# One add moved from VectorE to GpSimd in a windowed-attention block, with two padded q tiles and another order of ScalarE's q copies

## The chip, the cores and the metric

The kernel runs on the 8 cores of one Trainium2 chip; each core takes two of the sixteen images and the cores exchange nothing. The metric is the device time in microseconds of the slowest core, as the median of several runs. A profile records one execution; its rows below are of the slowest core of that execution (core 5) where nothing else is said.

## What is computed

One block of a vision network on x of 16 x 256 x 40 x 40, in float32: attention within windows of 14 x 14, a projection, a residual and a normalization, then an MLP of 256 to 2048 to 256 with a second residual and normalization. The attention is cascaded over four heads: the features that a head returns are added to the input of the next.

```python
for i in range(NH):                      # 4 heads, one after the other
    if i > 0:
        feat = feat + chunks[i]
    qkv = _conv1x1(feat, Wqkv[i], bqkv[i])
    q, k, v = jnp.split(qkv, [KEY_DIM, 2 * KEY_DIM], axis=1)
    q = depthwise_conv_5x5(q, Wdw[i]) + bdw[i]          # per channel, padded by 2
    attn = jnp.einsum('bcn,bcm->bnm', q, k) * SCALE + bias[i]
    attn = jax.nn.softmax(attn, axis=-1)
    feat = jnp.einsum('bdm,bnm->bdn', v, attn)
    feats.append(feat)
out = _conv1x1(jax.nn.relu(concat(feats)), Wproj, bproj)
x = layernorm(src + out)
return layernorm(x + fc2(gelu(fc1(x))))
```

The 5 x 5 depthwise convolution of q is the part that the change is about: 25 taps, each a product of a shifted q with one weight per channel, and their sum.

## The kernel before

A core has nine pairs of windows, in three groups of three pairs. A **turn** is one head of one group: 12 turns, in an order that goes round the groups, so that a head of a group has two other turns between it and the next head of the same group. A turn has six **units** (half a pair each). The loop of each engine goes over **steps**, one unit per step: the exponentials of unit s, the transposes of s-1, the second matmul of s-2 and so on. Into the steps of one turn the front of the next is woven: `front_of(s)` gives the next turn t and a step number k from -2 to 3. `Q_AT` = -2 is the step of the q copies. The q product of that turn (`q_product`, L530) stands on TensorE at the end of the step before; there it waits, among others, for `next_feat` of VectorE (L979), and `scores` (L568) of a later unit stand behind it.

The 25 taps of a turn are shared out. From turn 1 on VectorE takes 15 of them from a padded q in PSUM (`conv_taps`, L907 to L913): seven in step k=-1, four at k=0, four at k=1, in two chains that alternate between the tiles `conv[0]` and `conv[1]`; the last tap but one goes to `q_total` in PSUM. ScalarE multiplies five taps (`tap_product`, L764) into `tap_act`, and GpSimd takes five of its own and adds all ten up in `conv_pool` (L1136 to L1144), from a padded q in SBUF, `qpad`. In step k=3 VectorE joins the sums in `q_split`: one add of the second chain (L920), one of GpSimd's sum (L923), then the split into a high and a low part (L927, L929). SP then stacks q with three transfers (`stack_q`), and the scores of the next turn wait for them.

ScalarE runs the exponentials of the step first and then the two copies of q out of TensorE's product: into PSUM (L746, which VectorE's first tap waits for) and into `qpad` (L750, which GpSimd waits for). The copy into `qpad` waits until GpSimd is done with the turn before, as there is one `qpad`.

GpSimd also splits the weights of the projection and the MLP, 17 pieces of 128 x 512, into high and low parts (`split_piece`, L1150 and L1152): two pieces behind the taps of each of the first nine turns. SP loads a piece a turn ahead into one of four stage tiles. In the last turn GpSimd splits the first projection input (L1157, L1159), and behind it stands `rsqrt` of the first normalization (L1166). The MLP follows from about 197 us on; its GpSimd work is L1191.

Each engine has its own queue in program order; engines wait for each other with semaphores that are written out by hand.

Of the kernel before, what the change touches and what calls it, by code (L numbers as in the profile page):

```python
# [17 lines left out]
ALU = mybir.AluOpType  # L18
# [78 lines left out]
POOL_TAPS = 2, 5  # L97
Q_SPLIT_AT = 3

# [14 lines left out]
class Turn:  # L114


    def __init__(self, t):
        self.t, self.g, self.head = t, t % GROUPS, t // GROUPS
        self.units0, self.pairs0, self.chunks0 = UPT * t, GROUP * t, CHUNKS * t
        self.last = self.head == HEADS - 1  # L120
        self.taps_by, self.pool_taps = TAPS_BY[t > 0], POOL_TAPS[t > 0]
        self.dve_taps = max(self.taps_by.values())
        assert self.dve_taps + self.pool_taps + ACT_TAPS == TAPS

        self.conv_steps = self.dve_taps + 2
# [92 lines left out]
def build(nc, xa, relu_d, xrs, wqkv, bias, w1t, w2t, wpt, vec, ident_in, outs):  # L218
    ctx = ExitStack()
    with ctx:  # L220
# [26 lines left out]
        qpad = sb("qpad", [P, PADW, PADW])  # L247
        conv = [sb(f"conv{b}", [P, N]) for b in range(2)]
        conv_pool, tap = sb("conv_pool", [P, N]), sb("tap", [P, N])
# [42 lines left out]
        tsum = sb("tsum1", [P, TM]), relu[0][:, :, :].rearrange("p a n -> p (a n)")  # L292
# [24 lines left out]
        s_stage = [sem(f"weights_staged{b}") for b in range(4)]  # L317
# [33 lines left out]
        def tap_of(k):  # L351
            return qpad[:, k // 5:k // 5 + WR, k % 5:k % 5 + WR]
# [18 lines left out]
        stage = [t[:, 0:PIECE] for t in (*z, r, sq)]  # L371
# [5 lines left out]
        PER_TURN = -(-len(pieces) // (TURNS - 3))  # L377

        @block.sync
        def _(sp):  # L380
# [86 lines left out]
            for n in range(PER_TURN):  # L467
                load_piece(n)
            for t in ALL_TURNS:
                if t.t == TURNS - 1:  # L470

                    store_last(0)
                    for i in range(HEADS - 1):
                        await_(s_rf[GROUPS * i], 32)
                    await_(s_rl[0], 32)
                    load_proj(0)
                    store_last(1)
                block_k(t)
                stack_q(t)
# [6 lines left out]
                for n in range(PER_TURN * (t.t + 1), min(PER_TURN * (t.t + 2), len(pieces))):  # L486
                    load_piece(n)
                if t.t == 0:
                    residual(0)
# [28 lines left out]
        def _(pe):  # L518
# [25 lines left out]
            def v_product(t, n):  # L544
# [188 lines left out]
        def _(act):  # L733
# [5 lines left out]

            def copy_q(t):  # L740
                act.wait_ge(p_q, t.t + 1)
# [3 lines left out]
                src = win(front[:, 0:N])  # L745
                act.activation(padded(2 * QROW + 2), src, ACT.Identity, bias=col("bq", t.head)).then_inc(a_qp, 1)  # L746
                if t.t >= 1:

                    act.wait_ge(g_conv, t.pool0())
                act.activation(qpad[:, 2:2 + WR, 2:2 + WR], src, ACT.Identity, bias=col("bq", t.head)).then_inc(a_q, 1)  # L750

            def tap_product(t, n):
# [11 lines left out]
                act.activation(win(tap_act[n % 2][:, :]), tap_of(k), ACT.Copy, scale=col("dw", t.head * TAPS + k)).then_inc(a_tap, 1)  # L764
# [109 lines left out]
        def _(dve):  # L874
# [3 lines left out]
            dve.memset(qpad[:, :, :], 0.0).then_inc(s_set, 1)  # L878
# [17 lines left out]
            def conv_taps(t, a, b):  # L896
# [5 lines left out]
                for k in range(a, b):  # L902
# [7 lines left out]
                    else:  # L910

                        to = q_total if k == t.dve_taps - 2 else out
# [3 lines left out]
            def q_split(t):  # L916
# [152 lines left out]
            for s in range(FIRST_STEP, LAST_STEP):  # L1069
# [15 lines left out]
                for part in LN0_VEC.get(s, ()):  # L1085
                    if part == "add0":

                        dve.wait_ge(g_split, len(pieces))
# [25 lines left out]
        def _(pool):  # L1114
# [8 lines left out]
            def conv_taps(t):  # L1123
# [5 lines left out]
                else:  # L1129

                    pool.wait_ge(v_conv, t.conv0())
                for kind, n in t.pool_order:
                    if kind == "own":
                        k = t.dve_taps + n
                        out, w = tap if n else conv_pool, col("dw", t.head * TAPS + k)
                        pool.tensor_tensor(win(out[:, :]), tap_of(k), w.unsqueeze(2).broadcast_to([P, WR, WR]), ALU.mult).then_inc(g_conv, 1)  # L1136
                        if n:
                            pool.wait_ge(g_conv, done + t.added_by("own", n) - 1)
                            pool.tensor_tensor(conv_pool[:, :], conv_pool[:, :], tap[:, :], ALU.add).then_inc(g_conv, 1)
                    else:  # L1140
# [3 lines left out]
                        pool.tensor_tensor(conv_pool[:, :], conv_pool[:, :], tap_act[n % 2][:, :], ALU.add).then_inc(g_conv, 1)  # L1144
# [27 lines left out]
            for t in ALL_TURNS:  # L1172
# [3 lines left out]
                for n in range(PER_TURN * t.t, min(PER_TURN * (t.t + 1), len(pieces))):  # L1176
# [124 lines left out]
```

## Time and profile before

| | us |
|---|---|
| three runs | 531.47, 534.29, 533.71 (median 533.71) |
| the profiled execution's own time | 531.86 |
| its span on the slowest core (core 5) | 530.0 |
| spans of the eight cores | 524.6 to 530.0 |
| TensorE busy in the span | 478.9 (90%) |
| VectorE, ScalarE, GpSimd busy | 322.0, 298.2, 291.0 |

A busy time is the time in which an engine had an instruction; a duration in a timeline can overlap the next instruction's, so the distance from one start to the next (the pitch) can be shorter than the duration. What stands in brackets behind an instruction is the idle time of its engine ahead of it, and what ended it. Ends of TensorE instructions are modelled.

### The profile page before, as it was taken

What the parts mean: (1) busy time and instruction counts of PE and PEld (TensorE: products, weight loads), DVE (VectorE), ACT (ScalarE), POOL (GpSimd) and SP (SyncE); (2) the same over time, 40 slices, a digit from 0 to 9 for tenths busy, and PEclk for the clock granted to TensorE, in tenths of its full rate; (3) what the DMA queues carried; (4) which work ended last, traced back from release to release, by engine and by line L of the source; (5) the groups of instructions that cost most, each with busy time, mean ns of one, the idle gap of its engine ahead of it and who ended that gap; (6) DMA issues with size and microseconds to landing.
All of it is one profiled execution on the core that took longest, in us unless ns stands there. A gap on an engine that the chain in (4) does not pass through costs nothing.

```text
span 530.0 us, 8978 instructions; the slowest of 8 cores (524.6 to 530.0 us)
## 1 busy us (share of the span) xinstructions
PE 478.9 (90%) x2868; PEld 415.9 (78%) x2868; DVE 322.0 (61%) x865; ACT 298.2 (56%) x625; POOL 291.0 (55%) x360
## 2 busy tenths in 40 slices
PE   4588888888789879999999999999999999999981
PEld 3488777777678779998888888888888888888981
DVE  8889999998799782364344536444743564252443
ACT  4479889898789664543544354435434443544540
POOL 5888888886555214554455454546453644454541
PEclk9689999999899999999999999999999999999995
DMA  8645454554223513011002101110200020001010
GB/s 206 155 110 117 108 151 119 106 118 99 49 70 78 137 41 78 1 40 41 0 2 69 40 0 40 39 40 1 74 5 24 1 61 1 0 1 39 2 41 22
DMA packets 33676, 30.85 MB, mean 58 GB/s; under 512 B 5499, under 2 KB 27899, under 8 KB 33629
## 3 DMA queue, kind: packets, MB, share of 16 engines
q1 hardware_dynamic: 33629, 30.27, 22.8%
q8 instruction: 23, 0.38, 0.3%
q14 instruction: 24, 0.20, 0.1%
HBM read 16.15 MB, written 6.89 MB: 43 GB/s over the span
## 4 chain that ended last, share of the span: by engine, by line
PE 70%; DVE 15%; DMA 4%; ACT 4%; issue 3%; SPq 1%; POOL 1%; DVEq 0%; ACTq 0%
PE bank L678 27%; PE bank L691 26%; DVE conv L913 5%; PE bank L629 3%; DVE nscore L955 3%; PE bank L598 3%; DMA room<-room 3%; PE bank L530 2%; PE bank L655 2%; PE bank L568 2%; ACT prob L795 2%; PE bank L581 1%; PE bank L658 1%; DVE room L940 1%; SPq L452 1%
## 5 line engine op out<-in xcount | busy, mean ns | idle before, releaser
L1191 POOL TENSOR_TENSOR room<-x_in,h_hi 128x504 fp32r<-128x504 f32 (+2 forms) x112 | 140.3, 1253 | 158.2 <-ACT x_in L841 81.2
L838 ACT ACTIVATE h_hi<-bank,vecs 128x504 fp32r<-128x504 f32 (+2 forms) x112 | 72.1, 644 | 172.9 <-PE bank L678 172.8
L691 PE MATMUL bank<-h_hi,w2h 128*128 128x504 f32 (+2 forms) x224 | 82.9, 370 | 0.1
L691 PE MATMUL bank<-room,w2h 128*128 128x504 f32 (+2 forms) x224 | 82.9, 370 | 0.0
L691 PE MATMUL bank<-h_hi,w2l 128*128 128x504 f32 (+2 forms) x224 | 82.8, 370 | 0.0
L841 ACT ACTIVATE x_in<-bank,vecs 128x504 f32<-128x504 f32 (+2 forms) x112 | 71.2, 636 | 0.0
L598 PE MATMUL bank<-vt,probt 98*98 98x98 f32 x576 | 62.8, 253 | 0.0
L795 ACT ACTIVATE prob<-nscore,nmax 98x196 f32<-98x196 f32 x144 | 57.9, 453 | 4.0 <-DVE nmax L955 3.0
L678 PE MATMUL bank<-room,w1h 128*128 128x504 f32 x192 | 59.9, 393 | 0.0
L598 PEld LDWEIGHTS bank<-vt,probt 98*98 98x98 f32 x576 | 56.8, 170 | 0.0
L568 PE MATMUL bank<-room 128*98 128x392 f32 x72 | 31.3, 435 | 27.2 <-DVE nmax L955 17.0
L913 DVE SCALAR_TENSOR_TENSOR conv<-bank,vecs,conv 128x196 f32<-128x196 f32 x147 | 52.4, 414 | 0.0
L955 DVE CUSTOM_DVE_ANT_0 nscore<-bank,nbias 98x196 f32<-98x196 f32 x144 | 45.9, 356 | 9.9 <-PE bank L568 8.4
L678 PE MATMUL bank<-z_hi,w1h 128*128 128x504 f32 (+2 forms) x128 | 46.8, 366 | 1.2 <-DVE z_lo L1065 1.1
L691 PEld LDWEIGHTS bank<-h_hi,w2h 128*128 128x128 f32 x224 | 42.1, 188 | 6.9 <-issue 0.3
L691 PEld LDWEIGHTS bank<-room,w2h 128*128 128x128 f32 x224 | 42.1, 188 | 6.6
L691 PEld LDWEIGHTS bank<-h_hi,w2l 128*128 128x128 f32 x224 | 42.1, 188 | 6.4
L678 PE MATMUL bank<-z_lo,w1h 128*128 128x504 f32 (+2 forms) x128 | 46.0, 359 | 0.0
L678 PE MATMUL bank<-z_hi,w1l 128*128 128x504 f32 (+2 forms) x128 | 45.8, 358 | 0.0
L1144 POOL TENSOR_TENSOR conv_pool<-conv_pool,tap_act 128x196 f32<-128x196 f32 x60 | 36.0, 601 | 12.5 <-ACT tap_act L764 4.4
L678 PEld LDWEIGHTS bank<-room,w1h 128*128 128x128 f32 x192 | 35.5, 188 | 6.7
L568 PEld LDWEIGHTS bank<-room 128*98 128x98 f32 x72 | 12.1, 168 | 36.0 <-DVE nmax L955 23.5
(122 smaller groups left out, 926.0 us busy)
## 6 DMA issues: line engine op xcount, KB each, us to landing
x_in<-in_xa SPq DMA_DIRECT2D x12, 294.0 KB, 3.9
room<-room SPq DMA_DIRECT2D x24, 147.0 KB, 2.5
room<-room SPq DMA_DIRECT2D x36, 98.0 KB, 2.0
relu_d<-relu SPq DMA_DIRECT2D x18, 147.0 KB, 3.5
proj_in<-relu_d SPq DMA_DIRECT2D x9, 168.0 KB, 2.8
y<-in_xr SPq DMA_DIRECT2D x9, 168.0 KB, 2.9
out<-r SPq DMA_DIRECT2D x9, 168.0 KB, 2.4
y<-in_xr SPq DMA_DIRECT2D x6, 196.0 KB, 3.0
```

The source lines that it names most:

```text
L568: pe.matmul(sc[0:HALF, 0:2 * N], q_stack[t.t % 2][:, p, HALF * half:HALF * half + HALF], k_blocks[t.t % 2][:, :, p, :], start=True, stop=T ...
L598: mm = pe.matmul(mix[pair % 2][0:HALF, to:to + MOVED], probt[unit % 2][:, h, HALF * n:HALF * (n + 1)], v_flat[t.t % 3][:, v:v + MOVED], st ...
L629: mm = pe.matmul(proj_bank(p, c)[:, 0:T], w[:, kk, c * P:(c + 1) * P], x, start=n == 0, stop=n == 3 * KT - 1)
L678: mm = pe.matmul(hid[f % 2][:, 0:T], w[:, k, f * P:(f + 1) * P], x[:, k, :], start=n == 0, stop=n == 3 * KT - 1)
L691: mm = pe.matmul(acc[c][:, 0:T], w[:, f, c * P:(c + 1) * P], x[:, (p * FB + f) % HRING, 0:T], start=f == 0 and n == 0, stop=f == FB - 1 an ...
L795: e = act.activation(prob[b][:, m, :], nscore[b][:, m, :], ACT.Exp, bias=nmax[b][:, m:m + 1], scale=-1.0)
L838: act.activation(h_hi[:, b % HRING, 0:T], hid[f % 2][:, 0:T], ACT.Gelu, bias=col("b1", f)).then_inc(a_g, 1)
L841: act.activation(h_f[b % 3][:, 0:T], hid[f % 2][:, 0:T], ACT.Gelu, bias=col("b1", f)).then_inc(a_g, 1)
L913: ins = dve.scalar_tensor_tensor(win(to), tap_in_psum(k), w, win(out), ALU.mult, ALU.add)
L955: ins = dve.tensor_tensor_reduce(nscore[b][:, h, :], sc[0:HALF, N * h:N * h + N], nbias[:, t.head, u % 2, :], 1.0, BIG, ALU.add, ALU.min, ...
L1144: pool.tensor_tensor(conv_pool[:, :], conv_pool[:, :], tap_act[n % 2][:, :], ALU.add).then_inc(g_conv, 1)
L1191: pool.tensor_tensor(h_lo[:, b % HRING, 0:T], h_f[b % 3][:, 0:T], h_hi[:, b % HRING, 0:T].bitcast(F32), ALU.subtract).then_inc(g_hl, 1)
```

## The change

- From turn 1 on (`joined`) GpSimd adds VectorE's second chain (`conv[1]`, complete after VectorE's last tap but one) to its own sum, as its last add of the turn. The last tap but one therefore stays in `conv[1]`, and `q_split` has one add of two tiles in SBUF (first chain and GpSimd's sum) into `q_total` in place of two adds.
- `qpad` and `conv_pool` are doubled and alternate from turn to turn.
- ScalarE's copy into `qpad` is a step of its own, `copy_q_pool`, issued ahead of the exponentials of the step `Q_AT`; the copy into PSUM stays behind them. TensorE's `v_product` now waits for the copy into PSUM, which comes last.
- The stage tiles are three (`z[1]`, `r`, `sq2`) in place of four, and the 17 pieces are spread over the turns as 3, 2, nine times 1, and 3 (`PIECES_AT`) in place of two a turn. The wait for all splits ahead of the first residual add goes, as no stage tile is written there any more.
- `conv` and `tap` become parts of one tile, `conv_room`, which the first normalization uses again later.

```diff
+PIECES_AT = [3, 2] + [1] * (TURNS - 3) + [3]
...
+        self.joined = t > 0
+        self.conv_steps = self.dve_taps + (1 if self.joined else 2)
...
+        self.pool_order += [("vector", 0)] if self.joined else []
...
-        qpad = sb("qpad", [P, PADW, PADW])
+        qpad = sb("qpad", [P, 2, PADW, PADW])
...
-        stage = [t[:, 0:PIECE] for t in (*z, r, sq)]
+        stage = [t[:, 0:PIECE] for t in (z[1], r, sq2)]
...
                 if n == 0:
-                    pe.wait_ge(a_q, t.t + 1)
+                    pe.wait_ge(a_qp, t.t + 1)
...
+            def copy_q_pool(t):
+                act.wait_ge(p_q, t.t + 1)
+                if t.t >= 2:
+                    act.wait_ge(g_conv, ALL_TURNS[t.t - 1].pool0())
+                act.activation(qpad[:, t.t % 2, 2:2 + WR, 2:2 + WR], win(front[:, 0:N]), ACT.Identity, bias=col("bq", t.head)).then_inc(a_q, 1)
+
             def copy_q(t):
-                act.wait_ge(p_q, t.t + 1)
                 if t.t >= 1:
                     act.wait_ge(v_qs, 2 * t.t)
-                src = win(front[:, 0:N])
-                act.activation(padded(2 * QROW + 2), src, ACT.Identity, bias=col("bq", t.head)).then_inc(a_qp, 1)
-                if t.t >= 1:
-                    act.wait_ge(g_conv, t.pool0())
-                act.activation(qpad[:, 2:2 + WR, 2:2 + WR], src, ACT.Identity, bias=col("bq", t.head)).then_inc(a_q, 1)
+                act.activation(padded(2 * QROW + 2), win(front[:, 0:N]), ACT.Identity, bias=col("bq", t.head)).then_inc(a_qp, 1)
...
             for s in range(FIRST_STEP, LAST_STEP):
                 t, k = front_of(s)
+                if t and k == Q_AT:
+                    copy_q_pool(t)
                 if 0 <= s < UNITS:
                     exps(s)
                 if t and k == Q_AT:
...
-                dve.tensor_tensor(q_total, q_total, rest, ALU.add).then_inc(v_conv, 1)
-                dve.wait_ge(v_conv, done + 1)
-                dve.wait_ge(g_conv, t.pool_end())
-                dve.tensor_tensor(q_total, q_total, conv_pool[:, :], ALU.add).then_inc(v_conv, 1)
+                if t.joined:
+                    dve.wait_ge(g_conv, t.pool_end())
+                    dve.tensor_tensor(q_total, rest, conv_pool[t.t % 2][:, :], ALU.add).then_inc(v_conv, 1)
...
-                else:
-                    pool.wait_ge(v_conv, t.conv0())
+                elif t.t >= 2:
+                    pool.wait_ge(v_conv, ALL_TURNS[t.t - 1].conv0())
...
+                    elif kind == "vector":
+                        pool.wait_ge(v_conv, t.conv0() + t.dve_taps - 1)
+                        pool.wait_ge(g_conv, done + t.added_by("vector", 0) - 1)
+                        pool.tensor_tensor(conv_pool[t.t % 2][:, :], conv_pool[t.t % 2][:, :], conv[t.dve_taps % 2][:, :], ALU.add).then_inc(g_conv, 1)
...
-                for n in range(PER_TURN * t.t, min(PER_TURN * (t.t + 1), len(pieces))):
+                for n in range(sum(PIECES_AT[:t.t]), sum(PIECES_AT[:t.t + 1])):
                     split_piece(n)
```

## Rows read from the trace of the kernel before

**Rows 1.** Windows of core 5: length, then busy us of each engine (instructions), clock, DMA.

```profile
33.00:73.00 40.00, 34.44 (x305) 30.81 (x303) 38.18 (x156) 36.07 (x92) 33.73 (x54) 1.00 0.48 115
```

**Rows 2.** Timeline of VectorE, one turn: start, duration, what, [idle before, releaser].

```profile
85.29 0.37 DVE L920 TENSOR_TENSOR bank<-bank,conv 128x196 f32<-128x196 f32 x1
85.69 0.37 DVE L923 TENSOR_TENSOR bank<-bank,conv_pool 128x196 f32<-128x196 f32 x1
...
86.77 0.41 DVE L979 SCALAR_TENSOR_TENSOR x_in<-bank,vecs,x_in 128x196 f32<-128x196 f32 x1
...
88.91 0.36 DVE L955 CUSTOM_DVE_ANT_0 nscore<-bank,nbias 98x196 f32<-98x196 f32 x1 [0.62 <-PE bank L568]
...
89.48 0.48 DVE L907 TENSOR_SCALAR conv<-bank,vecs 128x196 f32<-128x196 f32 x1
...
99.47 0.37 DVE L920 TENSOR_TENSOR bank<-bank,conv 128x196 f32<-128x196 f32 x1
```

**Rows 3.** Timeline of TensorE, the same turn.

```profile
83.99 0.42 PE L568 MATMUL bank<-room 128*98 128x392 f32 x1 [0.43 <-DVE nmax L955]
...
87.28 1.23 PE L530 MATMUL bank<-x_in,wq 128*128 128x196 f32 x6
88.22 0.48 PE L568 MATMUL bank<-room 128*98 128x392 f32 x1
```

**Rows 4.** Timeline of ScalarE, the same turn and a step ahead of it.

```profile
79.83 0.80 ACT L795 ACTIVATE prob<-nscore,nmax 98x196 f32<-98x196 f32 x2
80.52 0.60 ACT L785 ACTIVATE vt<-bank 98x512 f32<-98x512 f32 x1
...
87.78 0.81 ACT L795 ACTIVATE prob<-nscore,nmax 98x196 f32<-98x196 f32 x2
88.56 0.40 ACT L746 ACTIVATE bank<-bank,vecs 128x196 f32<-128x196 f32 x1
88.88 0.42 ACT L750 ACTIVATE qpad<-bank,vecs 128x196 f32<-128x196 f32 x1
```

**Rows 5.** Timeline of GpSimd, the same turn.

```profile
89.38 0.51 POOL L1136 TENSOR_TENSOR conv_pool<-qpad,vecs 128x196 f32<-128x196 f32 x1 [1.28 <-ACT qpad L750]
...
98.21 0.62 POOL L1150 TENSOR_SCALAR w2h<-z 128x512 fp32r<-128x512 f32 x1
98.91 1.28 POOL L1152 TENSOR_TENSOR w2l<-z,w2h 128x512 fp32r<-128x512 f32 x1
```

**Rows 6.** Timelines of the start: ScalarE and VectorE, then GpSimd and VectorE.

```profile
7.16 0.40 ACT L746 ACTIVATE bank<-bank,vecs 128x196 f32<-128x196 f32 x1 [4.94 <-PE bank L530]
...
7.67 0.48 DVE L907 TENSOR_SCALAR conv<-bank,vecs 128x196 f32<-128x196 f32 x1 [1.15 <-ACT bank L746]
...
19.15 0.51 POOL L1136 TENSOR_TENSOR conv_pool<-qpad,vecs 128x196 f32<-128x196 f32 x1
...
28.04 0.36 DVE L920 TENSOR_TENSOR bank<-bank,conv 128x196 f32<-128x196 f32 x1
```

**Rows 7.** Cores: span and mean granted clock of two of the eight.

```profile
core 5: 530.0 us, clock 0.969
core 6: 525.9 us, clock 0.976
```

**Rows 8.** Timeline of TensorE: two first scores of a turn that wait for stacked q.

```profile
120.08 0.42 PE L568 MATMUL bank<-room 128*98 128x392 f32 x1 [1.94 <-DMA room<-room]
...
135.67 0.65 PE L568 MATMUL bank<-room 128*98 128x392 f32 x1 [2.54 <-DMA room<-room]
```

**Rows 9.** Timelines: VectorE's L1042 alone, then beside a GpSimd op in the MLP.

```profile
187.51 0.57 DVE L1042 TENSOR_TENSOR tsum<-sq 128x392 f32<-128x392 f32 x1 [0.43 <-ACT sq L829]
...
260.15 0.94 DVE L1042 TENSOR_TENSOR relu<-sq 128x392 f32<-128x392 f32 x1 [2.19 <-ACT sq L829]
...
259.38 1.29 POOL L1191 TENSOR_TENSOR room<-x_in,h_hi 128x504 fp32r<-128x504 f32 x1 [1.91 <-PE bank L691]
```

**Rows 10.** Timeline of GpSimd behind the last turn: its rsqrt.

```profile
189.55 1.03 POOL L1166 TENSOR_TENSOR rcol<-vcol,small 98x4 f32<-98x4 f32 x1 [11.69 <-DVE vcol L1045]
```

More of the change, by code:

```diff
@@ L246, in build @@
         x_in = [sb(f"x_in{g}", [P, GROUP, N]) for g in range(GROUPS)]
-        qpad = sb("qpad", [P, PADW, PADW])
-        conv = [sb(f"conv{b}", [P, N]) for b in range(2)]
-        conv_pool, tap = sb("conv_pool", [P, N]), sb("tap", [P, N])
+        qpad = sb("qpad", [P, 2, PADW, PADW])
+        conv_room = sb("conv_room", [P, 3 * N])
+        conv = [conv_room[:, N * b:N * (b + 1)] for b in range(2)]
+        conv_pool, tap = [sb(f"conv_pool{b}", [P, N]) for b in range(2)], conv_room[:, 2 * N:3 * N]
         tap_act = [sb(f"tap_act{b}", [P, N]) for b in range(2)]
@@ L316, in build @@
         s_gate, v_gate = sem("sync_waited"), sem("vector_waited")
-        s_stage = [sem(f"weights_staged{b}") for b in range(4)]
+        s_stage = [sem(f"weights_staged{b}") for b in range(3)]
         g_split_hi, g_split = sem("weights_hi_done"), sem("weights_split")
@@ L349, in win, with tap_of @@
             return ap.rearrange("p (a b) -> p a b", a=WR)
-        def tap_of(k):
-            return qpad[:, k // 5:k // 5 + WR, k % 5:k % 5 + WR]
+        def tap_of(t, k):
+            return qpad[:, t.t % 2, k // 5:k // 5 + WR, k % 5:k % 5 + WR]
         def padded(a):
@@ L376, in build @@
                 pieces.append((src[:, c:c + PIECE], fl[0][:, c:c + PIECE], fl[1][:, c:c + PIECE]))
-        PER_TURN = -(-len(pieces) // (TURNS - 3))
+        assert sum(PIECES_AT) == len(pieces)
         @block.sync
@@ L466, in _ @@
             load_x(2, 0)
-            for n in range(PER_TURN):
+            for n in range(PIECES_AT[0]):
                 load_piece(n)
@@ L485, in _ @@
                     load_x(t.g, t.head + 1)
-                for n in range(PER_TURN * (t.t + 1), min(PER_TURN * (t.t + 2), len(pieces))):
+                for n in range(sum(PIECES_AT[:t.t + 1]), sum(PIECES_AT[:t.t + 2])):
                     load_piece(n)
@@ L877, in _ @@
             dve.memset(ones[:, :], 1.0).then_inc(s_set, 1)
-            dve.memset(qpad[:, :, :], 0.0).then_inc(s_set, 1)
+            dve.memset(qpad[:, :, :, :], 0.0).then_inc(s_set, 1)
             dve.memset(qps[:, :], 0.0).then_inc(s_set, 1)
@@ L910, in conv_taps @@
                     else:
-                        to = q_total if k == t.dve_taps - 2 else out
+                        to = q_total if k == t.dve_taps - 2 and not t.joined else out
                         ins = dve.scalar_tensor_tensor(win(to), tap_in_psum(k), w, win(out), ALU.mult, ALU.add)
@@ L919, in q_split @@
                 dve.wait_ge(v_conv, done)
-                dve.tensor_tensor(q_total, q_total, rest, ALU.add).then_inc(v_conv, 1)
-                dve.wait_ge(v_conv, done + 1)
-                dve.wait_ge(g_conv, t.pool_end())
-                dve.tensor_tensor(q_total, q_total, conv_pool[:, :], ALU.add).then_inc(v_conv, 1)
+                if t.joined:
+                    dve.wait_ge(g_conv, t.pool_end())
+                    dve.tensor_tensor(q_total, rest, conv_pool[t.t % 2][:, :], ALU.add).then_inc(v_conv, 1)
+                else:
+                    dve.tensor_tensor(q_total, q_total, rest, ALU.add).then_inc(v_conv, 1)
+                    dve.wait_ge(v_conv, done + 1)
+                    dve.wait_ge(g_conv, t.pool_end())
+                    dve.tensor_tensor(q_total, q_total, conv_pool[t.t % 2][:, :], ALU.add).then_inc(v_conv, 1)
                 dve.wait_ge(v_conv, t.conv0() + t.conv_steps)
@@ L1086, in _ @@
                     if part == "add0":
-                        dve.wait_ge(g_split, len(pieces))
                         add_proj(0, 0)
@@ L1143, in conv_taps @@
                         pool.wait_ge(g_conv, done + t.added_by("act", n) - 1)
-                        pool.tensor_tensor(conv_pool[:, :], conv_pool[:, :], tap_act[n % 2][:, :], ALU.add).then_inc(g_conv, 1)
+                        pool.tensor_tensor(conv_pool[t.t % 2][:, :], conv_pool[t.t % 2][:, :], tap_act[n % 2][:, :], ALU.add).then_inc(g_conv, 1)
             def split_piece(n):
```

11 lines of the change are left out of this document (5 added, 6 removed).

## The prediction

> **What bounds the kernel now.** I read the page first: TensorE is busy for 90% of the span, but the second half (the MLP) is almost all TensorE, and the change touches only the first 175 us, where twelve turns of attention run. There the slices give VectorE nine tenths, and the windows view puts it at 38.18 us of 40 between 33 and 73 us [rows 1]. So an instruction taken off VectorE looks like time. To see whether it is, I laid the timelines of the engines beside each other for one turn, with T the start of its q product (T = 87.28) [rows 2 to 5]. The reader is to see three things.
>
> First, VectorE is idle in one place of the turn. It ends its read of step k=4 and then waits 0.62 us for a score matmul that stands behind the q product on TensorE [rows 2, 3]. That stretch of TensorE begins with the scores at 83.99, which wait for VectorE's read of step k=2, and runs without a real gap through the product (87.28) to the scores at 88.22. VectorE's q_split (L920 at 85.29, and the three steps behind it) lies inside this stretch, so it has cover of 0.62 us. Its only other way into the path is next_feat (L979 at 86.77, done at 87.18), which the product also waits for; TensorE comes free at about the same time, so hardly 0.1 us is to be had there.
>
> Second, from the first tap (L907 at 89.48 = T+2.20) to L920 at 99.47 VectorE runs with hardly a gap: 9.99 us. Whatever delays the first tap delays the whole turn.
>
> Third, ScalarE starts the q copy L746 at 88.56 = T+1.28, which is the modelled end of the product (87.28 + 1.23 = 88.51) and 0.05 more. The exponentials ahead of it (L795 at 87.78) need no q product; they fill the time in which ScalarE would wait for it [rows 3, 4]. The copy into PSUM (done 88.96) is ready 0.52 us before the first tap wants it.
>
> **The change, part by part.**
>
> *The removed VectorE add.* L920 and L923 lie 0.40 us apart (85.29 to 85.69, durations 0.37), so one add less in each of 11 turns is 4.4 us of VectorE time. By the first point it falls into the 0.62 us wait, which becomes about 1.0 us: I count 0 for an ordinary turn (bounds 0 and 0.1 a turn through next_feat). What is left, an add of two SBUF tiles, I price as L920, 0.37 us.
>
> *ScalarE's order.* The copy into qpad now goes ahead of the exponentials and must wait for the q product. It can start when L746 does now, T+1.28; the 0.78 us from 87.78 on, in which the exponentials run today, stand empty. Then come, at the pitches of the rows: 0.32 us for the copy (88.56 to 88.88), 0.69 for the two exponentials (79.83 to 80.52, a place where the next one follows at once), 0.40 for the copy into PSUM [rows 4]: done at T+2.69. VectorE's tap follows a ScalarE copy by 0.11 us in turn 0 (7.56 to 7.67) [rows 6], so T+2.80 in place of T+2.20: **0.60 us more** a turn (no time at all for the semaphore would give 0.49; full durations in place of pitches, 0.42 + 0.81 + 0.40, give 0.82). What is queued behind the waiting copy: the exponentials, the PSUM copy, a tap product and a copy of probabilities, all some 0.5 us later; TensorE wants those only after 90.8, so only the first tap hurts. It has no cover, since everything behind it on VectorE is dense. Turns 2 to 11 have exponentials in this step: 10 x 0.60 = **+6.0** (bounds 4.9 and 8.2). Turn 0 has none; its PSUM copy goes behind the other by one pitch, and its tap (L907 at 7.67) waited for exactly that: **+0.3**.
>
> *GpSimd.* One more add a turn, 0.74 us at the pitch of its dependent adds. GpSimd starts 0.32 us sooner (its wait for qpad, 1.28 us in the row, ends a copy sooner) and has time from its last add to the next start [rows 5]; an ordinary turn takes it 8.83 us today (89.38 to 98.21), 9.6 then, and a piece 2 us, of some 14. The second qpad and sum take a wait from ScalarE and one from GpSimd that no long idle time shows: 0. Pieces of weights go from two a turn for nine turns to 3, 2, nine times 1, and 3. The third piece in turn 0 (0.70 + 1.28 us [rows 5]) moves GpSimd's turn 1 from 19.15 to about 21.1, and with the added add its sum is ready at about 30.6, where VectorE wants it at 28.04 [rows 6]. That is up to 2.5 us, but TensorE, the saved add and idle time of a start not yet dense take most of it: I take **+0.5** (bounds 0 and 2.5). SP now waits with pieces 3 and 4 for splits of turn 0 that are done by then; ahead of it are no loads that anyone needs sooner: 0. Three pieces before turn 11 stand in the DMA queue ahead of the stores of the last relus, and their splits lie before GpSimd's rsqrt, which waits 11.69 us today, so 5.9 us fit [rows 10]; VectorE's own work of the first normalization may meet them (the lock, below). For both I take **+0.6** (bounds 0 and 1.8).
>
> *Late transfers.* The profiled time comes from core 5, 4.1 us longer than core 6 [rows 7]. In two of its turns the first score waits long for the stacked q, 1.94 and 2.54 us on TensorE [rows 8]. In the changed kernel q_split ends 0.40 us sooner against T and the taps 0.60 later, so such a transfer has 1.0 us more before VectorE needs it: **-2.0** on the slowest core (two turns; bounds 0, and -4.1 if core 5 becomes like core 6).
>
> *Sum.* 0.3 + 0.5 + 6.0 + 0.6 - 2.0 = +5.4. Against the profiled execution's own time (531.86: span 530.0 and 1.86 around it) that is 537.3. The median of the runs shown, 533.71, is 1.85 higher, which I put down to more of the late transfers; some of that goes too, so I add 1.2: **538.5**.
>
> **Rivals.**
>
> *The lock (slower still).* The joined add reads two tiles in SBUF; all that VectorE does in a turn today has at most one there beside columns (L907 and L913 read PSUM, L920 PSUM and a sum). The MLP stage shows what such an add does beside GpSimd: L1042 on 392 columns takes 0.57 us alone, and 0.94 when it starts at 260.15 inside a GpSimd op that runs from 259.38 to 260.67 [rows 9]: 0.37 us for 0.52 of remaining time. The joined add falls at T + 12.19 + 0.60 = T+12.8. GpSimd's long split L1152 (1.28 us) begins at T+11.63 today [rows 5], and with -0.32 + 0.74 at T+12.05; if the last ScalarE product, half a microsecond later, paces it, at about T+12.7. In the first case 0.54 us remain and 0.39 are lost, which the saved 0.40 pays for. In the second VectorE either slips in ahead, or meets the whole op and loses 1.28 - 0.15 = 1.13: next_feat and with it the q product come 1.13 - 0.40 = 0.73 us late, in nine turns (2 to 10): 538.5 + 6.6 = 545. It decides from the point at which the add is issued behind the start of L1152. The Trainium skill ("SBUF — State Buffer", section "SBUF: two separate sides") says that the port pair the two engines share is an exclusive lock held for the whole instruction, taken also by a VectorE op with two SBUF inputs against a GpSimd op that reads SBUF; the rows [rows 9] agree. By that rule every turn with a split is exposed; by the rows alone only those with the bad phase.
>
> *The saved add counts (faster).* Place: the stretch from L920 to the next score read. Price: 11 x 0.40 = 4.4 us, so 533.71 - 4.4 + 0.3 = about 529.6. It decides if the tap's wait doesn't open, for which the product would have to end 0.6 us sooner against the taps, and if VectorE and not TensorE ends that stretch. For: the share of 38.18 in 40. Against: the 0.62 us wait for TensorE, and L746 starting as the product ends. The Trainium skill ("Perfetto Trace Analysis", section "Optimizing Scalar/DVE Operations") says that where VectorE is saturated, moving work to GpSimd may make sense; by that sentence alone this rival would be the forecast, and the timeline with its TensorE wait speaks against it.
>
> *Late transfers were most of it (no change).* If the smaller loads in turns 2 to 8 and the added 1.0 us take away all that core 5 lost (-4.1), and the end costs nothing, the sum is 0.3 + 0.5 + 4.9 - 4.1 = +1.6: 535.3, or 533.5 with the 1.85 of the median gone as well. For: core 6 runs without their cost. Against: a core without late turns pays the whole 6.8 and then becomes the slowest: 525.9 + 6.8 + 1.9 = 534.6 before the end's cost.
>
> **How the numbers follow.** Forecast 0.55 (its own range 535 to 541), lock 0.2, late transfers 0.17, faster 0.08. Half a per cent, about what a measurement of this kernel can tell from no change, is 2.7 us: 531.0 to 536.4 is the same. Of the forecast's 0.55 I put 0.08 below 536.4. Slower 0.47 + 0.2 = 0.67, same 0.08 + 0.17 = 0.25, faster 0.08. The range leaves out the faster case and goes from 533.0 (late transfers, with the start's bound of 0) to 545 (lock).
>
> **What would show it.** Right: VectorE's first tap waits for the PSUM copy (L746's successor) in turns 2 to 11, at T+2.8; the q products lie 0.60 us farther apart than now on a core without late transfers; ScalarE idles some 0.85 us for the q product ahead of the exponentials; the read behind the product waits about 1.0 us. Wrong: products as far apart as now, or a first tap that starts at T+2.2. The lock would show as a joined add of 0.8 us or more, or idle time ahead of it, with a GpSimd split beside it. The back of GpSimd's turn 1 would show as a wait of VectorE near 28 to 31 us.

## The result, and the profile after

The changed kernel took 537.41 us in the median of 12 runs (534.32 to 538.25), the kernel before, run beside it, 533.01 (531.41 to 536.64): a ratio of 1.0074, 95% interval 1.0051 to 1.0096. That is slower by 0.7%, 1.1 us from the forecast. The forecast stood on a median of three runs (533.71), where twelve give 533.01: it had put the rise at 4.8 us, and 4.4 were measured. That the sum came so near is partly luck: its parts were off in both directions, and most of that cancelled. The profiled execution took 538.12 us (span 536.2, core 0).

The page of the changed kernel: busy time, share and instructions of each engine.

```profile
PE 480.1 (90%) x2868; PEld 419.1 (78%) x2868; DVE 320.6 (60%) x854; ACT 294.8 (55%) x625; POOL 298.3 (56%) x371
```

The windows view of core 0 for the stretch of [rows 1] (columns as there). VectorE has fallen from 38.18 to 35.72 us of 40, and yet a turn takes longer (14.34 us in place of 14.06, below): the rest of the 40 us stands as idle time ahead of instructions.

```profile
33.00:73.00 40.00, 32.86 (x285) 29.72 (x285) 35.72 (x145) 32.63 (x86) 30.34 (x50) 0.99 0.41 97
```

One turn on core 0 (q product at T = 91.39), VectorE, answering to [rows 2]. L931 is the joined add, L992 next_feat, L968 the score read, L916 the first tap.

```profile
89.59 0.38 DVE L931 TENSOR_TENSOR bank<-conv_room,conv_pool 128x196 f32<-128x196 f32 x1
90.00 0.36 DVE L940 CAST room<-bank 128x196 fp32r<-128x196 f32 x1
...
90.68 0.41 DVE L992 SCALAR_TENSOR_TENSOR x_in<-bank,vecs,x_in 128x196 f32<-128x196 f32 x1
...
92.98 0.36 DVE L968 CUSTOM_DVE_ANT_0 nscore<-bank,nbias 98x196 f32<-98x196 f32 x1 [0.74 <-PE bank L574]
...
94.06 0.48 DVE L916 TENSOR_SCALAR conv_room<-bank,vecs 128x196 f32<-128x196 f32 x1 [0.43 <-ACT bank L757]
```

TensorE in the same turn (L604 the second matmul, L536 the q product, L574 the scores), answering to [rows 3].

```profile
90.70 0.86 PE L604 MATMUL bank<-vt,probt 98*98 98x98 f32 x8
91.39 1.19 PE L536 MATMUL bank<-x_in,wq 128*128 128x196 f32 x6
92.28 0.48 PE L574 MATMUL bank<-room 128*98 128x392 f32 x1
```

ScalarE in the same turn, answering to [rows 4]: the copy into qpad (L751), the exponentials, the copy into PSUM (L757).

```profile
92.62 0.43 ACT L751 ACTIVATE qpad<-bank,vecs 128x196 f32<-128x196 f32 x1 [0.91 <-PE bank L536]
92.94 0.80 ACT L802 ACTIVATE prob<-nscore,nmax 98x196 f32<-98x196 f32 x2
93.64 0.38 ACT L757 ACTIVATE bank<-bank,vecs 128x196 f32<-128x196 f32 x1
```

GpSimd in the same turn, answering to [rows 5]: the added add (L1154), then a weight piece (L1165, L1167), then the first tap of its next turn.

```profile
88.56 0.60 POOL L1154 TENSOR_TENSOR conv_pool<-conv_pool,conv_room 128x196 f32<-128x196 f32 x1
89.14 0.62 POOL L1165 TENSOR_SCALAR w1h<-sq 128x512 fp32r<-128x512 f32 x1
89.84 1.28 POOL L1167 TENSOR_TENSOR w1l<-sq,w1h 128x512 fp32r<-128x512 f32 x1
93.12 0.52 POOL L1147 TENSOR_TENSOR conv_pool<-qpad,vecs 128x196 f32<-128x196 f32 x1 [2.00 <-ACT qpad L751]
```

The reader is to see the first tap: it stands at T+2.67, where it stood at T+2.20, and it waits 0.43 us for the copy into PSUM. But next_feat, 0.71 us ahead of the q product's start, is done at T-0.30, where it was done at T-0.10 [rows 2], and the product now follows the matmul ahead of it after 0.69 us.

The start on core 0, VectorE and GpSimd, answering to [rows 6]: three pieces (first and last shown), GpSimd's turn 1, and the joined add that waits for it.

```profile
15.48 0.62 POOL L1165 TENSOR_SCALAR wph<-z 128x512 fp32r<-128x512 f32 x1 [0.61 <-DMA z<-in_wpt]
...
20.78 1.27 POOL L1167 TENSOR_TENSOR w1l<-sq,w1h 128x512 fp32r<-128x512 f32 x1
22.00 0.51 POOL L1147 TENSOR_TENSOR conv_pool<-qpad,vecs 128x196 f32<-128x196 f32 x1
...
31.03 0.60 POOL L1154 TENSOR_TENSOR conv_pool<-conv_pool,conv_room 128x196 f32<-128x196 f32 x1
31.60 0.62 POOL L1165 TENSOR_SCALAR w1h<-z 128x512 fp32r<-128x512 f32 x1
...
31.74 0.69 DVE L931 TENSOR_TENSOR bank<-conv_room,conv_pool 128x196 f32<-128x196 f32 x1 [2.56 <-POOL conv_pool L1154]
```

The end on core 0, behind the last turn's taps: GpSimd's split of the first projection input (L1172), the first projection on TensorE (L635), and the rsqrt, which answers to [rows 10].

```profile
179.05 0.85 POOL L1172 TENSOR_SCALAR proj_hi<-proj_in 128x784 fp32r<-128x784 f32 x1 [4.16 <-DMA proj_in<-relu_d]
...
181.86 0.69 PE L635 MATMUL bank<-proj_hi,wph 128*128 128x392 f32 x1 [3.40 <-POOL proj_in L1174]
...
196.15 1.03 POOL L1181 TENSOR_TENSOR rcol<-vcol,small 98x4 f32<-98x4 f32 x1 [8.49 <-DVE vcol L1058]
```

The spans, answering to [rows 7]: core 0 is the slowest by what happens at the end, where its projection input came late; core 7 waits 0.61 us for its own and not 4.16.

```profile
core 0: 536.2 us, clock 0.974
...
core 7: 528.0 us, clock 0.975
```

To see by stage where the time went, I read the starts of the twelve q products and of the first matmul of the MLP (fc1) from the TensorE timeline of all cores. The slowest cores are core 5 before and core 0 after. What was predicted is sorted into the stages: an ordinary turn +0.60; start +0.8 and turn 2; late transfers -2.0; end +0.6 and turn 11.

| stage | predicted | slowest core | mean of 8 cores |
|---|---|---|---|
| to q product of turn 3 | +1.4 | 45.10 to 48.37: +3.3 | 45.44 to 47.74: +2.3 |
| turn 3 to turn 11 | +2.8 | 116.49 to 114.73: -1.8 | 113.83 to 115.05: +1.2 |
| turn 11 to first fc1 | +1.2 | 35.45 to 40.55: +5.1 | 35.22 to 36.89: +1.7 |
| sum | +5.4 | 197.04 to 203.65: +6.6 | 194.49 to 199.68: +5.2 |

Behind the first fc1 nothing changes (333.0 us before, 332.6 after).

### The profile page after: what moved, and what is told of

Same layout as the page of the kernel before. It is cut to its first block, busy times and chain, and to the rows that moved or that the text cites. A ratio compares the mean times of both kernels' runs of the same rounds, so it can differ in the third digit from the quotient of the medians.

```text
span 536.2 us, 8988 instructions; the slowest of 8 cores (528.0 to 536.2 us)
## 1 busy us (share of the span) xinstructions
PE 480.1 (90%) x2868; PEld 419.1 (78%) x2868; DVE 320.6 (60%) x854; ACT 294.8 (55%) x625; POOL 298.3 (56%) x371
## 4 chain that ended last, share of the span: by engine, by line
PE 69%; DVE 14%; DMA 4%; ACT 4%; POOL 4%; issue 3%; SPq 1%; DVEq 0%; ACTq 0%; POOLq 0%
PE bank L684 26%; PE bank L697 26%; DVE conv_room L922 5%; PE bank L635 4%; PE bank L604 3%; DVE nscore L968 2%; ACT prob L802 2%; PE bank L661 2%; DMA z<-in_wpt 2%; PE bank L536 2%; PE bank L587 1%; PE bank L574 1%; PE bank L664 1%; DMA proj_in<-relu_d 1%; DVE attended L982 1%
## 5 line engine op out<-in xcount | busy, mean ns | idle before, releaser
L604 PE MATMUL bank<-vt,probt 98*98 98x98 f32 x576 | 63.7, 255 | 0.0
L574 PE MATMUL bank<-room 128*98 128x392 f32 x72 | 31.6, 439 | 30.3 <-DVE nmax L968 23.8
L604 PEld LDWEIGHTS bank<-vt,probt 98*98 98x98 f32 x576 | 57.6, 172 | 0.0
L922 DVE SCALAR_TENSOR_TENSOR conv_room<-bank,vecs,conv_room 128x196 f32<-128x196 f32 x158 | 55.1, 414 | 0.0
L968 DVE CUSTOM_DVE_ANT_0 nscore<-bank,nbias 98x196 f32<-98x196 f32 x144 | 45.9, 356 | 8.6 <-PE bank L574 7.4
L810 ACT ACTIVATE probt<-bank 98x392 f32<-98x392 f32 x72 | 35.4, 492 | 12.8 <-PE bank L587 12.6
L574 PEld LDWEIGHTS bank<-room 128*98 128x98 f32 x72 | 12.2, 169 | 38.6 <-DVE nmax L968 30.4
```

What stands on the lines that cost most here:

```text
L574: pe.matmul(sc[0:HALF, 0:2 * N], q_stack[t.t % 2][:, p, HALF * half:HALF * half + HALF], k_blocks[t.t % 2][:, :, p, :], start=True, stop=T ...
L604: mm = pe.matmul(mix[pair % 2][0:HALF, to:to + MOVED], probt[unit % 2][:, h, HALF * n:HALF * (n + 1)], v_flat[t.t % 3][:, v:v + MOVED], st ...
L810: act.activation(probt[unit % 2][:, :, :].rearrange("p a b -> p (a b)"), tr[unit % 2][0:HALF, 0:2 * N], ACT.Copy).then_inc(a_pt, 1)
L922: ins = dve.scalar_tensor_tensor(win(to), tap_in_psum(k), w, win(out), ALU.mult, ALU.add)
L968: ins = dve.tensor_tensor_reduce(nscore[b][:, h, :], sc[0:HALF, N * h:N * h + N], nbias[:, t.head, u % 2, :], 1.0, BIG, ALU.add, ALU.min, ...
```

## The experiments

Times are the ratio to the kernel before, run beside each, with its 95% interval, and in us that ratio by 533.0. "Turn" is the median distance of q products from turn 3 to turn 11 over the eight cores of the profile, "turn 3" the mean start of that turn's q product, "end" the mean time from the q product of turn 11 to the first fc1 (in brackets the longest). The mean of "turn 3" is sure to some 0.5 us only: changed, end none and loads later start alike and give 47.74, 48.05 and 48.28.

| kernel | ratio (interval) | us | turn | turn 3 | end |
|---|---|---|---|---|---|
| before | 1 | 533.0 | 14.06 | 45.44 | 35.22 (35.45) |
| changed | 1.0074 (1.0051 to 1.0096) | 537.0 | 14.34 | 47.74 | 36.89 (40.55) |
| order back | 1.0018 (0.9996 to 1.0040) | 534.0 | 13.83 | 47.50 | 35.47 (36.29) |
| front two | 1.0035 (1.0015 to 1.0054) | 534.9 | 14.34 | 46.45 | 35.98 (37.11) |
| end none | 1.0040 (1.0024 to 1.0056) | 535.1 | 14.34 | 48.05 | 35.19 (35.41) |
| all three | 0.9942 (0.9918 to 0.9966) | 529.9 | 13.83 | 45.45 | 34.72 (35.12) |
| before, new order | 1.0075 (1.0055 to 1.0095) | 537.0 | 14.58 | 46.75 | 35.78 (35.92) |
| two-input split | 1.0176 (1.0150 to 1.0202) | 542.4 | 14.59 | 49.39 | 38.30 (40.22) |
| all three, single | 0.9953 (0.9934 to 0.9973) | 530.5 | 13.87 | 45.34 | 34.63 (34.67) |
| loads later | 1.0107 (1.0079 to 1.0135) | 538.7 | 14.34 | 48.28 | 38.72 (40.35) |

**Order back.** ScalarE's order of before in the changed kernel.

```diff
-                    pe.wait_ge(a_qp, t.t + 1)
+                    pe.wait_ge(a_q, t.t + 1)
...
-                if t and k == Q_AT:
-                    copy_q_pool(t)
                 if 0 <= s < UNITS:
                     exps(s)
                 if t and k == Q_AT:
                     copy_q(t)
+                    copy_q_pool(t)
```

> The changed kernel with ScalarE's order of before: the copy of q into qpad again behind the exponentials and behind the copy into PSUM; the joined add, the doubled buffers and the 3, 2, 1, ..., 3 pieces stay. Theory (the order is the cost of a turn, less what the saved add gives back): the first tap goes from 2.67 us behind the q product's start back to 2.20, and the distance of q products on an undisturbed core from 14.34 us to 13.87 if the whole 0.47 comes back, at least to 14.06 if TensorE ends the stretch before the product. Over ten turns that is 2.8 to 4.7 us: 532.7 to 534.6, start (third q product near 47.7) and end as in the changed kernel. Rival (the order has cover, the added work of GpSimd or the start and the end carry all of the loss): tap at 2.20, but turns stay at 14.34 and the time at 537.

The turn went to 13.83, 0.51 less. On core 4 of this kernel the tap stands at T+2.15 (T = 88.18), 0.52 earlier than in the changed one, so all that the tap lost was time of the turn. VectorE and TensorE there:

```profile
87.45 0.41 DVE L991 SCALAR_TENSOR_TENSOR x_in<-bank,vecs,x_in 128x196 f32<-128x196 f32 x1
...
88.18 1.19 PE L536 MATMUL bank<-x_in,wq 128*128 128x196 f32 x6
...
90.33 0.48 DVE L915 TENSOR_SCALAR conv_room<-bank,vecs 128x196 f32<-128x196 f32 x1
```

And 13.83 is 0.23 under the turn of before: the saved add is worth that much a turn. With the order back the kernel is level with the one before; the start (47.50) still costs it 2 us. Its time fell by 3.0 us and not by ten times 0.51, in part because late transfers are back: turn 3 to 11 is 1.6 us over eight times 13.83 in the mean of the cores, where the changed kernel has 0.33 over eight times 14.34. Its end is shorter than that of the changed kernel, though its last pieces are the same.

**Front two.** One piece less ahead of GpSimd's turn 1.

```diff
-PIECES_AT = [3, 2] + [1] * (TURNS - 3) + [3]
+PIECES_AT = [2, 2, 2] + [1] * (TURNS - 4) + [3]
```

> The changed kernel with pieces 2, 2, 2, then eight times 1, and 3: one piece less in front of GpSimd's turn 1, nothing else. Theory (the third piece in turn 0 delays GpSimd's turn 1, and VectorE's joined add waits for it): that wait, which ends at 31.7 us on core 0, shrinks by the 2.0 us of a piece at most, the mean start of the q product of turn 3 goes from 47.75 us to 45.8 to 46.5, and the time by 1.2 to 2.0 us, to 535.4 to 536.2. Rival (the added add in turn 1 or the order of ScalarE makes the late start): the q product of turn 3 stays at 47.5 or later and the time at 537.

Turn 3 came 1.3 us sooner, with turns of 14.34 as before the edit: the third piece was that cost. The time fell by 0.4% (the two intervals just touch), somewhat more than expected; the end is shorter too, which this edit doesn't explain.

**End none.** No piece in the last turn.

```diff
-PIECES_AT = [3, 2] + [1] * (TURNS - 3) + [3]
+PIECES_AT = [3, 2, 2, 2, 2] + [1] * 6 + [0]
```

> The changed kernel with pieces 3, 2, 2, 2, 2, then six times 1, and none in the last turn. Theory (three loads ahead of the stores of the last relus, and their splits, make the end longer): the time from the q product of turn 11 to the first fc1, 35.6 to 36.2 us on most cores and 39.4 and 40.6 on two, becomes 35.1 to 35.5 on all, and no core is 4 us late; the slowest core of a run gains 0.5 to 4 us, the median 1 to 3: 534.4 to 536.4. Rival (the late cores are late by their stores and loads alone, as they would be without the pieces): two of eight cores still take 39 us or more, and the median moves by 0.5 at most.

The end is 35.1 to 35.4 us on every core, and the time 0.3% less (the two intervals just touch). So the long ends need the last three pieces; but order back and front two keep these pieces too, and there no core's end is over 37.11, so the pieces don't bring an end of 39 or 40 in every profile. The smaller part of the cost is to be seen on core 2 of the changed kernel, which has no late input and still an end of 36.15: the first add of the normalization (L1045, two SBUF tiles) falls onto GpSimd's last split. Both engines there, changed kernel:

```profile
182.06 1.27 POOL L1167 TENSOR_TENSOR w2l<-r,w2h 128x512 fp32r<-128x512 f32 x1
...
182.22 1.53 DVE L1045 TENSOR_TENSOR conv_room<-y 128x392 f32<-128x392 f32 x1
```

The same add on core 4 without the pieces:

```profile
181.34 0.57 DVE L1045 TENSOR_TENSOR conv_room<-y 128x392 f32<-128x392 f32 x1
```

1.53 less 0.57 is 0.96, and the ends of these two cores differ by 0.98 (36.15 and 35.17). On cores 3, 5, 6 and 7 of the changed kernel the add takes 1.12, 1.43, 1.33 and 1.05 us, which is 0.48 to 0.86 more than alone, and their ends are 0.43 to 0.82 over 35.17, each within 0.05 of what its add lost. On core 4 the add came first and took 0.57; GpSimd's split beside it then took 1.56 us in place of 1.27. Why its end is late as well (35.74) was not found.

**All three.** The order of before, and two pieces in each of the first six turns, one in the next five, none in the last.

```diff
-PIECES_AT = [3, 2] + [1] * (TURNS - 3) + [3]
+PIECES_AT = [2] * 6 + [1] * 5 + [0]
```

> All three at once: ScalarE's order of before, and pieces six times 2, five times 1, none in the last turn; the joined add on GpSimd and VectorE and the doubled buffers stay. Theory (the joined add is worth 0.18 us a turn, the order, the start and the end are what the change pays): turns of 13.87 us, q product of turn 3 near 45.5, end 35.1 to 35.5: 533.0 less 11 x 0.18 is 531.0, and down to 529 if late transfers on the slowest core are hidden by it. Rival (the saved add is worth nothing, since TensorE ends the stretch ahead of the q product): turns of 14.06 and 533. A second rival: with two pieces GpSimd's turn (8.83 + 0.74 + 4 us) is too full for 13.87, the joined add waits for it, and turns 1 to 5 take 14.3 us or more.

This is the version that beats both: 0.58% under the kernel before. What is left of the change in it is the joined add, the doubled buffers, and the three stage tiles with the wait that they made needless. The turn is 13.83 with two pieces as with one, so GpSimd isn't too full. VectorE's wait for GpSimd's turn 1, 2.56 us above on core 0 of the changed kernel, is 0.43 to 0.98 here on seven cores and 2.44 on one. Core 1:

```profile
28.41 0.69 DVE L930 TENSOR_TENSOR bank<-conv_room,conv_pool 128x196 f32<-128x196 f32 x1 [0.54 <-POOL conv_pool L1153]
```

**Before with the new order alone.** `copy_q` is parted into two as in the change.

```diff
-                    pe.wait_ge(a_q, t.t + 1)
+                    pe.wait_ge(a_qp, t.t + 1)
...
                 t, k = front_of(s)
+                if t and k == Q_AT:
+                    copy_q_pool(t)
                 if 0 <= s < UNITS:
                     exps(s)
                 if t and k == Q_AT:
                     copy_q(t)
```

> The kernel before with ScalarE's new order alone: the copy of q into qpad ahead of the step's exponentials, the copy into PSUM behind them; both chains of VectorE, GpSimd's work, the single buffers and the pieces are those of before. Theory (the order costs what the first tap moves, and without the saved add nothing is given back): the tap goes from 2.20 us behind the q product's start to 2.70 to 2.80, the distance of q products from 14.06 to 14.55 to 14.66 us, ten turns make 4.9 to 6.0, some of it back by hidden late transfers: 536.5 to 538. Rival (the order is partly covered, as the changed kernel's 14.34 against 14.06 would say if the saved add were worth nothing): turns of 14.34, 535 to 536.

Turns of 14.58. With this the four corners are there: two adds 14.06 and 14.58, joined add 13.83 and 14.34. The order costs 0.52 and 0.51, the joined add gives 0.23 and 0.24, and neither depends on the other. The corners differ in pieces and buffers as well, but these hardly move a turn: two pieces leave it at 13.83 (all three), single buffers make it 13.87 (below). VectorE on core 2 (T = 88.78): the tap at T+2.71, and the wait of 0.62 for the scores as in [rows 2].

```profile
90.41 0.36 DVE L958 CUSTOM_DVE_ANT_0 nscore<-bank,nbias 98x196 f32<-98x196 f32 x1 [0.62 <-PE bank L568]
...
91.49 0.48 DVE L910 TENSOR_SCALAR conv<-bank,vecs 128x196 f32<-128x196 f32 x1 [0.43 <-ACT bank L751]
```

**Two-input split.** GpSimd's first op of a piece takes longer, to make the joined add meet it.

```diff
-                pool.tensor_scalar(hi, src, 1.0, 0.0, ALU.mult, ALU.add).then_inc(g_split_hi, 1)
+                pool.tensor_tensor(hi, src, ones[:, 0:1].broadcast_to([P, PIECE]), ALU.mult).then_inc(g_split_hi, 1)
```

> The changed kernel with the first of GpSimd's two ops of a weight piece written as a product of two tensors (the weights times a broadcast column of ones, the same result) in place of a product with a constant: GpSimd then takes about 1.28 us for it in place of 0.62, and VectorE's joined add, which today starts 0.47 us into it and takes 0.37, meets it in every turn. Theory (a lock: an add of two SBUF tiles reads only when the GpSimd op beside it has ended; today's adds that start 0.14 into the op take 0.69, those that start 0.47 into it 0.37): the add takes 1.28 - 0.47 + 0.22 = 1.0 us, next_feat ends 0.65 later, of which 0.2 is slack against TensorE, turns go from 14.34 to 14.8 us; with up to 2 us more behind three longer pieces in turn 0 and up to 1 at the end: 542 to 545. Rival (no lock against such an op; the adds that took 0.69 had another cause): adds of 0.37, turns of 14.34, and only the start and the end cost: 538.5 to 540.5.

The op took 1.04 us, not 1.28, so the sizes were off, but the mechanism held: the add starts 0.47 into it and takes 0.78 to 0.80 in place of 0.37, in five to nine of the ten turns of each core; in the others it starts sooner and takes longer, up to 1.12. GpSimd and VectorE on core 0:

```profile
90.86 1.04 POOL L1165 TENSOR_TENSOR w1h<-sq,small 128x512 fp32r<-128x512 f32 x1
...
91.33 0.79 DVE L931 TENSOR_TENSOR bank<-conv_room,conv_pool 128x196 f32<-128x196 f32 x1
```

One rule gives all the durations seen: the add ends 0.22 us behind the end of the GpSimd op that it met, if that is later than its own 0.37. 1.04 - 0.47 + 0.22 = 0.79 here; 0.62 - 0.14 + 0.22 = 0.70 (0.69 at 31.74 above); 0.62 - 0.45 + 0.22 = 0.39 (0.38 at 89.59 above). The add on 392 columns, 0.57 alone, needs 0.42 behind the end: 1.27 - 0.16 + 0.42 = 1.53, and the 0.94 of [rows 9] is 0.52 + 0.42. The Trainium skill ("SBUF — State Buffer", section "SBUF: two separate sides") calls this an exclusive lock for the whole instruction; the runs agree, both for GpSimd's product with a constant and for its ops of two tensors. The turn grew by 0.25 where the add grew by 0.42, since next_feat had slack.

**All three, with single buffers.** One qpad and one conv_pool.

```diff
-                if t.t >= 2:
+                if t.t >= 1:
 
-                    act.wait_ge(g_conv, ALL_TURNS[t.t - 1].pool0())
+                    act.wait_ge(g_conv, t.pool0())
...
-                elif t.t >= 2:
+                else:
 
-                    pool.wait_ge(v_conv, ALL_TURNS[t.t - 1].conv0())
+                    pool.wait_ge(v_conv, t.conv0())
```

> The version with ScalarE's order of before and pieces six times 2, five times 1 and none, but with one padded q and one GpSimd sum in place of two each: ScalarE's copy into qpad waits again for GpSimd's whole last chain, GpSimd's first tap for the last joined add. Theory (the doubled buffers take away waits on which nothing hangs in this order: GpSimd's last add ends 2.2 us ahead of the q product, the joined add 1.4 us ahead): turns of 13.83 and the same time as with two, 529.5 give or take 1. Rival (in the turns that run behind GpSimd, 1 and 2, the second buffer lets ScalarE and GpSimd start earlier): the q product of turn 3 comes 0.5 to 1 us later than 45.45 and the time is 530 to 531.

The intervals overlap (0.9934 to 0.9973 against 0.9918 to 0.9966), turn 3 and the end are the same: no price of the doubled buffers can be told from none, as expected. The turn is 13.87 in place of 13.83, so a gain of 0.04 a turn by the second buffers is not excluded.

**Loads later.** The three last loads behind the load of the projection input.

```diff
+                if t.t < TURNS - 2:
+                    for n in range(sum(PIECES_AT[:t.t + 1]), sum(PIECES_AT[:t.t + 2])):
+                        load_piece(n)
...
                     load_proj(0)
+                    for n in range(sum(PIECES_AT[:t.t]), len(pieces)):
+                        load_piece(n)
                     store_last(1)
```

> The changed kernel with only the issue of the last three weight loads moved: SP gives them to the queue behind the load of the first projection input, in place of ahead of the first store of a last relu. The three pieces, their splits on GpSimd and all else stay. Theory (on the two late cores the loads, which take 6.4 us there and 4.2 on another, hold up the store and the load behind them, so that GpSimd waits 4.16 us for the projection input and TensorE 3.40 for GpSimd): no core waits over 2 us for the projection input, the time from the q product of turn 11 to the first fc1 is 35.6 to 36.5 us on all cores, mean 36.0, and the time falls by 0.5 to 1.5 us, to 536 to 537. Rival (the splits on GpSimd are the cost, by their place ahead of its rsqrt and beside VectorE's normalization): the same 36.9 in the mean, two late cores again or all of them later, since the splits now wait for the loads; 537.4 or more.

My theory missed, and so did the rival: the input is no longer late on most cores (GpSimd waits 0.7 to 1.1 us for it on six, not 4.16, but still 2.4 and 2.9 on cores 3 and 7), and seven ends of eight are 37.4 to 40.4. The loads now stand ahead of the stacked q of the last turn, and its first score waits for that on the other six: 1.0 to 2.0 us on four, 2.81 and 3.29 on cores 2 and 6. TensorE on core 2:

```profile
183.61 0.65 PE L577 MATMUL bank<-room 128*98 128x392 f32 x1 [2.81 <-DMA room<-room]
```

The DMA view of this core from 165 to 195 us: transfers, size of one, median us from issue to landing.

```profile
room<-room SPq DMA_DIRECT2D x2, 147.0 KB, 4.7
room<-room SPq DMA_DIRECT2D x3, 98.0 KB, 3.7
```

Core 0 of the kernel without pieces there has 2.4 and 2.0 us for such transfers. So moving the loads moved most of the wait to what now comes behind them, which fits loads that hold up the queue wherever they stand in the last turn; which transfer held up which was not tried one by one.

## Why the prediction was right and wrong

*What bounds the kernel.* Right for the taps: whatever delays the first one delays the turn, and the 0.52 by which it moved came back as 0.51 when undone. Wrong for the stretch of TensorE behind them, as the removed add shows.

*ScalarE's order, +6.0.* The mechanism was right and the size somewhat off: 0.60 a turn was predicted, 0.51 to 0.52 measured, some 5.2 in ten turns. The tap stood at T+2.67 and not T+2.80, since the qpad copy starts at T+1.23 and not T+1.28, and the tap follows the start of the PSUM copy by 0.42 us, not 0.51 (0.40 + 0.11). Only the second of these belongs to the order: with the new order alone the qpad copy on core 2 starts at T+1.28 and the tap at T+2.71. Turn 0's +0.3 came as priced: the two copies lie 0.32 us apart there (7.74 and 8.06 on core 0). The wait of ScalarE for the product (0.91) was near the 0.85 named; the score read waits 0.74, not 1.0, since part of the saved add went into the turn.

*The removed add, 0.* The step that failed in an ordinary turn: "TensorE comes free at about the same time, so hardly 0.1 us is to be had there". I had taken the modelled end of the matmul ahead of the product for the time at which TensorE is free. In the kernel before that is this row:

```profile
86.40 0.86 PE L598 MATMUL bank<-vt,probt 98*98 98x98 f32 x8
```

Its end is 87.26, and the product starts at 87.28. But in the changed kernel the product follows the same matmul after 0.69 us, not 0.88: the 0.86 overlaps with the next instruction. In turns 4 to 11 of all cores, the product follows such a group of eight after 0.69 or 0.70 us in the changed kernel and after 0.87 to 1.01 in the one before. So the product had waited 0.19 us for next_feat; in the two-input kernel, where next_feat again ends as late (T-0.11), the product again comes 0.91 behind that matmul. And the scores behind the product now follow after 0.89 in place of 0.94. 0.19 + 0.05 is the 0.23 to 0.24 of the four corners: outside my bounds of 0 and 0.1. The rival in which the saved add counts was right in kind, at 0.23 of its 0.40. The sentence of the Trainium skill named for it ("Perfetto Trace Analysis", section "Optimizing Scalar/DVE Operations"), that work may sensibly go from a saturated VectorE to GpSimd, agrees with this case by those 0.23 us a turn.

*GpSimd's turn 1, +0.5 (bounds 0 and 2.5).* The place was right, a wait of VectorE that ends at 31.74 us; the size was not. The third piece cost 1.3 us with the new order and 2.05 with the old one (47.50 less 45.45, where turn 2 has a piece more besides), inside the bounds but two and a half to four times the value taken. My cover, "TensorE, the saved add and idle time of a start not yet dense", took about a third of the piece's 1.98 us at most, and not most of it.

*The end, +0.6 (bounds 0 and 1.8).* Without the pieces the mean end is 1.7 us shorter. Six cores lost 0.4 to 1.0, which on five of them is the lock, one of the two things that the term held. The other two lost 4.3 and 5.4, and one of them set the time: there the projection input came late. That the loads ahead of it were the cause is likely and not shown to the end: without them no core is late, on core 0 they take longer to land than on core 2, where the input is in time, and yet two other kernels have them and no such end. The last load in the DMA view from 165 to 195 us, core 0 and core 2:

```profile
r<-in_w2t SPq DMA_DIRECT2D x1, 256.0 KB, 6.6
...
r<-in_w2t SPq DMA_DIRECT2D x1, 256.0 KB, 4.3
```

I had named those loads ahead of the stores, but priced them together with the lock, from no row of their own. The wait costs more than itself: TensorE was idle for 3.40 us up to 181.86, its first matmul then took 0.69 us (0.44 for the same on core 2), and in the window from 180 to 190 us, in which that wait ends, the granted clock is 0.66 in the mean, part of it thus at the lower of its two levels (1.2 of 2.4 GHz); core 2 has 1.00 there, core 1, whose wait was 3.57, has 0.83. Windows view, core 0, columns as in [rows 1]:

```profile
180.00:190.00 10.00, 7.67 (x40) 7.25 (x40) 3.50 (x14) 2.00 (x5) 7.41 (x7) 0.66 0.15 35
```

How much of the 5.4 us is the clock's was not tried by itself.

*Late transfers, -2.0 (bounds 0 and -4.1).* Turn 3 to 11 lasts 114.73 on core 0, which is eight times 14.34: no late turn at all. Core 5 before had 116.49, 4.0 over eight times 14.06. The lower bound was the better value for the slowest core; in the mean of the cores the relief is 1.0 (1.35 less 0.33). That both moves were needed for it, as the term had it, agrees with the kernels that have one of them: 1.6 with the joined add (order back), 1.2 with the new order alone.

*The lock as a rival.* It was real, but it did not decide the ordinary turn: there the joined add comes 0.45 us into GpSimd's short op, and what is left of that op fits into the add's own 0.37. The long split starts 0.25 us behind the add. It did cost in two places: 0.32 us where VectorE had waited for GpSimd's sum (0.69), for then the add starts as GpSimd's next op does, and at the end.

So 538.5 was near 537.4 partly by luck. In the mean of the cores, +6.0 and 0 for ten turns were really +5.2 and -2.3 (2.8 by their length), the start +0.8 was 2.0, the end +0.6 was 1.4 and the relief -2.0 was -1.0: 5.2 against 5.4. On the slowest cores of the two profiles the start and the end were 3.0 and 4.8 and the relief -4.0, 6.6 together.

## What to carry to other kernels

Whether a saved instruction counts is read from the pitch at which the next engine could run, not from the modelled end of the instruction ahead: look for the same pair of instructions elsewhere in the trace without a wait between them. Price each moved step for itself and keep them apart in the kernel too: here one part was worth -0.23 a turn and another +0.51, and leaving the second out, with two weight pieces in place of three in the first turn and none in the last, made a kernel that is faster than before. A load that nobody waits for can still be what delays the transfers behind it, and at the end of a stage that may be all that TensorE has to wait for: price it from a row of its own.

## What the runs showed of the hardware

A VectorE add of two SBUF tiles beside a GpSimd op does not slow down in proportion: it ends 0.22 us (196 columns) or 0.42 (392 columns) behind the end of that op, or after its own 0.37 or 0.57 if that is later. Where the add came first, GpSimd's op was the longer one, 1.56 us in place of 1.27 (core 4 of the changed kernel). An add that waits for GpSimd's own result meets GpSimd's next op if that follows at once; in the changed kernel this cost it 0.32 us. And a TensorE wait of 2.81 us (loads later, core 2) came, like that of 3.40, with a mean granted clock of 0.66 in the ten microseconds from 180 to 190 us.
